# A recommender tower: ids for the one-hot compare copied from PSUM to SBUF as two-byte floats

**Profile.** One profiled execution on the slowest core, in us unless ns is written; L12 is line 12 of the kernel. 1 busy time (PEld: TensorE's weight loads), 2 busy tenths in 40 slices (PEclk: granted clock), 3 DMA queues, 4 the chain that ended last, 5 costly groups with the idle time before them and its releaser, 6 DMA issues.

```text
span 407.4 us, 7529 instructions
## 1 busy us (share of the span) xinstructions
PE 377.5 (93%) x2861; PEld 340.5 (84%) x2861; DVE 290.2 (71%) x581; ACT 207.6 (51%) x409; POOL 284.7 (70%) x299
## 2 busy tenths in 40 slices
PE   2768879898999999999999999999999999999997
PEld 1656769898889888988899988988889889878886
DVE  2984879999886788768986887777887685344210
ACT  3895617273626354463635446363544637555543
POOL 8877877777777777777777777777777777775000
PEclk9996989999999999999999999999999999999999
DMA  7993121434232434225242342324342252444120
GB/s 198 272 255 101 44 54 52 90 69 112 68 74 64 89 89 90 57 69 120 53 87 66 78 106 61 79 67 88 87 88 60 66 123 52 88 88 100 37 43 11
DMA packets 62729, 35.59 MB, mean 87 GB/s; under 512 B 51616, under 2 KB 56441, under 8 KB 62685
## 3 DMA queue, kind: packets, MB, share of 16 engines
q0 software_dynamic: 9280, 19.02, 18.0%
q1 hardware_dynamic: 52694, 15.44, 17.9%
q10 hardware_dynamic: 720, 0.66, 0.6%
HBM read 29.33 MB, written 5.76 MB: 86 GB/s over the span
## 4 chain that ended last, share of the span: by engine, by line
PE 79%; DVE 6%; POOL 5%; ACT 4%; issue 4%; DMA 2%; POOLq 0%; DVEq 0%
PE ring L494 23%; PE table_out L457 13%; PE table_out L458 12%; PE mlp L510 10%; PE mlp L518 7%; PE ring L479 5%; DVE one_hot L712 5%; PE mlp L512 3%; POOL looked_up L412 3%; ACT z L599 2%; PE spread_ids L423 2%; PE mlp L522 2%; POOL rows L412 2%; DMA rows<-in_tbl,idx 2%; ACT ct L594 1%
## 5 line engine op out<-in xcount | busy, mean ns | idle before, releaser
L412 POOL DMA_INDIRECT rows<-in_tbl,idx x272 | 260.7, 958 | 82.9 <-issue 81.7
L712 DVE TENSOR_SCALAR one_hot<-spread_ids,row_no 125x256 fp32r<-125x256 f32 x476 | 190.6, 473 | 2.7 <-PE spread_ids L423 1.5
L457 PE MATMUL table_out<-one_hot,tab_hi 125*128 125x256 f32 x472 | 124.7, 299 | 10.0 <-ACT one_hot L589 4.8
L458 PE MATMUL table_out<-one_hot,tab_lo 125*128 125x256 f32 x472 | 118.3, 286 | 0.0
L730 DVE COPY z<-ring 108x432 f32<-108x432 f32 x64 | 59.7, 933 | 78.0 <-PE ring L494 77.2
L494 PEld LDWEIGHTS ring<-ct 128*108 128x108 f32 x1024 | 105.2, 175 | 9.0 <-issue 4.6
L494 PE MATMUL ring<-ct 128*108 128x108 f32 x1024 | 108.4, 259 | 1.9 <-DVE ct L734 1.0
L457 PEld LDWEIGHTS table_out<-one_hot,tab_hi 125*128 125x128 f32 x472 | 90.8, 192 | 18.7 <-issue 6.1
L458 PEld LDWEIGHTS table_out<-one_hot,tab_lo 125*128 125x128 f32 x472 | 90.9, 193 | 0.0
L599 ACT COPY z<-ring 108x432 f32<-108x432 f32 x64 | 60.2, 941 | 51.8 <-PE ring L494 49.3
L576 ACT COPY looked_up<-table_out 128x256 f32<-128x256 f32 x59 | 22.6, 383 | 71.6 <-PE table_out L458 71.4
(11 more groups left out here) (40 smaller groups left out, 173.0 us busy)
## 6 DMA issues: line engine op xcount, KB each, us to landing
z_dram<-z SPq DMA_DIRECT2D x64, 87.8 KB
rows<-in_tbl,idx POOLq DMA_INDIRECT x272, 2.5
z<-in_tbl SPq DMA_DIRECT2D x9, 448.0 KB
pairs<-z_dram SPq DMA_DIRECT2D x14, 117.0 KB
pairs<-z_dram SPq DMA_DIRECT2D x7, 104.0 KB
w_sb<-in_W_top SPq DMA_DIRECT2D x1, 702.0 KB
dense_t<-in_dense_cols ACTq DMA_DIRECT2D x5, 128.0 KB, 2.5
w_sb<-in_W_top SPq DMA_DIRECT2D x1, 512.0 KB
```

Of the source, the lines that this page charges most:

```text
L412: pool.indirect_dma_start(gathered_rows(t, f), None, tables[table], bass.IndirectOffsetOnAxis(ap=idx[:, t, table:table + 1], axis=0)).then ...
L457: pe.matmul(table_bank(q), tab_hi[0:CROWS, k, c, :], hot, start=(c == 0), stop=False)
L458: pe.matmul(table_bank(q), tab_lo[0:CROWS, k, c, :], hot, start=False, stop=(c == CHUNKS - 1)).then_inc(one_hot_used, 1)
L712: dve.tensor_scalar(one_hot[:, (q * CHUNKS + c) % OH_BUFS, :], ids_bank(q)[0:CROWS, q % 2, :], row_no[0:CROWS, c:c + 1], None, ALU.is_equa ...
```

**Starting point.**

- measured time: 408.02 us median of 3 (406.5 to 408.29)
- profiled execution: time, span: 409.18 us, 407.4 us
- busy PE / PE loads: 377.5 us (93%) / 340.5 us (84%)
- busy DVE / ACT / POOL: 290.2 us (71%) / 207.6 us (51%) / 284.7 us (70%)
- mean granted TensorE clock: 0.987

**Task.**

```python
e = jnp.stack([tbl_0[ids[:, 0]], ..., tbl_25[ids[:, 25]]], axis=1)      # (2048, 26, 128)
combined = jnp.concatenate([e, r_dense_x[:, None, :]], axis=1)
interact = jnp.einsum('bfd,bgd->bfg', combined, combined)
z = interact[:, _TRIU_I, _TRIU_J]
h = jnp.concatenate([z, r_dense_x], axis=1)
h = jnp.maximum(h @ W_top1 + b_top1, 0.0)
h = jnp.maximum(h @ W_top2 + b_top2, 0.0)
y = h @ W_top3
```

**Modification.** From the ninth lookup on, ScalarE copies each pair of spread ids from PSUM to `ids_wide` in SBUF (two-byte floats, two buffers), and VectorE compares from there. TensorE's wait ahead of spreading a new pair is on the copy of the pair before instead of on VectorE's compares. On ScalarE the copy of a pair stands ahead of the read of the odd lookup before that pair.

```diff
+        ids_wide = sb("ids_wide", [CROWS, 2, 2, BLOCK], F16)
...
             def spread(p):
 
-                if p >= 2:
+                if p > HEAD_LOOKUPS // 2:
+                    pe.wait_ge(ids_copied, p - HEAD_LOOKUPS // 2)
+                elif p >= 2:
                     pe.wait_ge(one_hot_made, dve_made_count(1 if p == 2 else 2 * p - 1, CHUNKS - 1))
...
+            def copy_ids(p):
+
+                act.wait_ge(ids_spread, p + 1)
+                if p >= HEAD_LOOKUPS // 2 + 2:
+                    act.wait_ge(one_hot_made, dve_made_count(2 * p - 3, CHUNKS - 1))
+                n = min(2, LOOKUPS - 2 * p)
+                act.copy(ids_wide[:, p % 2, 0:n, :], spread_ids[0:CROWS, 0:n, :]).then_inc(ids_copied, 1)
+
...
             place_dense(0).then_inc(placed, 1)
+            copy_ids(HEAD_LOOKUPS // 2)
             read_table(HEAD_LOOKUPS - 1)
...
                     for q in gap_lookups(t, g):
+                        if q % 2 and q < LOOKUPS - 1:
+                            copy_ids((q + 1) // 2)
                         read_table(q)
...
-                if c == 0:
+                if c == 0 and q < HEAD_LOOKUPS:
                     dve.wait_ge(ids_spread, q // 2 + 1)
+                elif c == 0:
+                    dve.wait_ge(ids_copied, q // 2 + 1 - HEAD_LOOKUPS // 2)
                 if q * CHUNKS + c >= OH_BUFS:
                     dve.wait_ge(one_hot_used, q * CHUNKS + c - OH_BUFS + 1)
-                dve.tensor_scalar(one_hot[:, (q * CHUNKS + c) % OH_BUFS, :], ids_bank(q)[0:CROWS, q % 2, :],
+                ids_from = ids_bank(q)[0:CROWS, q % 2, :] if q < HEAD_LOOKUPS else ids_wide[:, q // 2 % 2, q % 2, :]
+                dve.tensor_scalar(one_hot[:, (q * CHUNKS + c) % OH_BUFS, :], ids_from,
                                   row_no[0:CROWS, c:c + 1], None, ALU.is_equal).then_inc(one_hot_made, 1)
```

**Effect.** The kernel now needs 6.2% more time.

The change makes the kernel slower: 435.88 us median (430.78 to 441.93, 4 runs) against 408.15 us (406.5 to 410.2, 4 runs); the ratio is 1.062, with a 95% interval of 1.054 to 1.070. The profiled execution of after is the longest of the four (441.93 us, span 440.1 us), some 6 us above the median and in a slower state than the other three, on which alone the ratio rests.

The account below looks back on a forecast made before the run. TensorE was taken to bound the kernel behind the head. From 408.0 us, 3 won early and 5.5 lost (4 to 5 later, about 1 in quarters with two lookups) gave 410.5 us, range 404 to 422.

Parts of the forecast that it names:

- goes to the end: GpSimd's back-to-back gathers cap a gain at about 3 us; if faster compares get in their way, the delay reaches the end.
- The compares' time: VectorE's eight compares per lookup: about 2 us instead of 3.2 if two-byte SBUF ids halve their time, otherwise nothing saved.
- The late copy: Third quarter of seven tiles: ScalarE's copy delays VectorE's next products read by 0.6 to 2.2 us; 4 to 5 lost.
- the removed wait: Early steady part: TensorE's three waits for compares before spreading new ids, 5.2 us, go away; 3 us counted as won.
- the faster end: Compares at half time put VectorE so far ahead that late copies cost nothing and the waits are won entire: 404 us.

**Why the prediction was wrong in size.**

The prediction said 410.5 us with a range to 422; the kernel took 435.88. Slower was right, but for the smaller of two reasons: that the direction came out owes something to luck.

- **The main cause: fast compares hold the gathers, and GpSimd's chain ends later.** The prediction said that gathers run back to back, that they cap any gain, and that a delay there "goes to the end"; it gave this no price in the sum. That is the step that failed. Measured in the changed kernel: 16 gathers behind the first 55 us take 1.3 to 3.5 us instead of 0.94, most of them across a run of eight compares of 2.15 us, about 31 us in all, and one at 52.15 us takes 5.58 across sixteen compares; the last gather starts 34.9 us later, and TensorE waits 22.6 us for gathered rows (1.9 before). Not all of it goes to the end: 10.7 of the 22.6 us lie from 56 to 120 us. With the compares at the plain rate (3.15 us for eight) and all else as changed, no gather behind the first 55 us takes over 1.1 us and the time is 417.05 us (ratio 1.019 in place of 1.062). With the fast compares kept, but 36 of 290 gathers left out, gathers are held as before (1087 ns on average) and the time is 414.89 us, against 409.12 for the kernel before with the same cut.
- **Why the fast compares do it.** With 256 columns on both sides eight compares take 2.15 us; read as 3 rows of 84 and written as one row of 252, from the same tile and type, they take 3.15 us, and the gathers are untouched. The Trainium skill, "VectorE: DVE Perf Modes", Mode 2×_2P, says that an operation with a single source, from SBUF, uses both read ports if the outermost counts of source and destination are even (or odd and equal). The trace agrees in both shapes, 2.15 against 3.15 us. The Trainium skill, "SBUF — State Buffer", Who interferes with whom, says that such an instruction contends with GpSimd for a shared pair of ports, and that whichever issues first keeps the pair for its whole instruction while the other is blocked. The trace agrees that one side pays, but not on the order or the length: a gather that starts 0.22 us ahead of eight fast compares is held until behind the last of them (3.18 us), and one that meets sixteen takes 5.58 us. Where every second compare is plain a gather behind the first 55 us takes 1.52 us at most and the kernel 413.38 us (ratio 1.010), so the hold lasts for the run of fast compares, not for one of them. That the ports are the reason is the Trainium skill's account; no run here looks at the ports themselves.
- **The compares' time** was estimated at about 2 us for eight if two-byte ids halve the 3.2 us; half would be 1.6, and measured are 2.15 us, or 2.3 to 2.6 where the gathers keep their time. The size was near, and the gain is what did the harm.
- **The late copy** was named and sized at 0.6 to 2.2 us in each of seven tiles, 4 to 5 us of it counted as lost: ScalarE copies the ids only after placing nine tables, so VectorE compares late and reads its products late. With plain compares TensorE waits 13.1 us for the products that VectorE reads late, up to 3.4 us at once; with the nine tables placed behind the copy, compares still plain, the time falls from 417.05 to 410.16 us, 6.9 us. The mechanism was right. That the removed wait pays for it in the first three tiles did not hold at the plain rate: 8.5 of the 13.1 us lie from 56 to 120 us. With fast compares the waits are shorter (4.6 to 5.4 us in all).
- **The removed wait** (TensorE no longer waits for the compares before it spreads new ids) was priced at 3 us won. Its 5.2 us did vanish, but TensorE then waited for gathered rows in the same stretch (7.9 us from 40 to 95 us). With the gathers undisturbed and the copy no longer late the kernel takes 410.16 us, ratio 1.003 (0.999 to 1.008) to before: no gain that can be measured. The 404 us named as the faster end is not the sum of its own terms either: 408.0 less the 5.2 us is 402.8.

Put together by ratios: 1.062 as changed, 1.019 with plain compares, 1.003 with the tables also placed behind the copy. The held gathers are worth about 4.3% net of the faster compares, the late copy at the plain rate 1.5%. What fast compares would be worth with no gather held is not shown.

That GpSimd was this close had been in the profile before: its busy share of 70% hides that the gathers follow each other every 1.25 us (0.95 us, and 0.30 us between two) with nothing waited for, so that it had only a few microseconds in hand at the last transposes (its last gather starts at 372.63, the transposes at 378.49).

**What to carry to other kernels.**

Before moving a VectorE operand from PSUM to SBUF to gain rate, look at what GpSimd does meanwhile: if it issues gathers back to back, a run of the faster instructions can hold one for the whole run, and the price is paid wherever TensorE comes to wait for the rows. Breaking the run with instructions at the plain rate shortened the longest hold here (a gather of 1.52 us against 3.53). And put a small copy that another engine waits for ahead of bulk work that nobody waits for yet: 2.4 us of placing ahead of a 0.62 us copy cost 6.9 us over seven tiles, with compares at the plain rate.

**What the runs showed of the hardware that was not expected.**

A gather is not held by every run of fast compares that it meets: in the changed kernel 31 of the 47 runs of eight, and three of the four runs of sixteen, leave every gather under 1.1 us, and there eight compares take 2.3 to 2.6 us in place of 2.15. What decides which of the two pays was not tested.

The waits for held gathers cost more than their length, since TensorE idles and its granted clock falls. Two stretches of time in the kernel before (length us, busy us of the engines, granted clock, DMA share, GB/s):

```profile
60.00:80.00 20.00, 18.80 (x165) 17.62 (x164) 18.52 (x38) 10.46 (x21) 15.12 (x17) 1.00 0.32 71
380.00:400.00 20.00, 19.55 (x151) 16.79 (x150) 4.07 (x5) 9.42 (x16) 0.00 (x0) 1.00 0.19 38
```

The same stretches in the changed kernel:

```profile
60.00:80.00 20.00, 14.10 (x105) 13.29 (x104) 10.25 (x23) 8.57 (x20) 15.43 (x16) 0.83 0.30 68
380.00:400.00 20.00, 13.75 (x92) 12.15 (x91) 4.26 (x5) 6.70 (x8) 15.09 (x16) 0.84 0.38 90
```

In the first, TensorE stands for 5.9 us up to 71.94, and the granted clock of the 20 us is 0.83 on average, between its two levels of 1.2 and 2.4 GHz; in the second it has a wait of 4.33 us up to 397.68, and the clock is 0.84. Over the span PE is busy 391.1 us for the work that took 377.5, and the changed kernel with 36 gathers left out has 377.9. The mean clock was 0.946 to 0.965 in all four runs of the changed kernel, and 0.987 in the profiled one of the kernel before.
